# Taking the branch early, the first scores before the last back-turn, and attention's closing steps inside the second expert stage

## The chip, the cores and the metric

The kernel runs on one NeuronCore of a Trainium2 chip. The metric is device time in microseconds (us) of one execution; the kernel before took a median of 905.53 us over 3 runs (903.57 to 906.29).

## The reference

A macaron block on x of shape (4, 1024, 128), float32 throughout: a mixture of experts, attention, and the same mixture of experts again.

```python
x = x + 0.5 * ffn(layernorm(x), Wr, br, W1, b1, W2, b2)   # 8 experts, top 2 of softmax gates, hidden 512, relu
x = x + attn(layernorm(x), Wq, Wk, Wv, Wo, qn_w, kn_w)    # 16 heads of 8, rms norm on q and k, full softmax over 1024
x = x + 0.5 * ffn(layernorm(x), Wr, br, W1, b1, W2, b2)
```

Per expert stage, token rows are routed to two of eight experts: `y = relu(x W1[i] + b1[i]) W2[i] + b2[i]`, weighted by the gate. The 4096 tokens are 32 tiles of 128 rows.

## The kernel before, in words

Each engine has its own instruction list, written out by hand; semaphores join them.

**Opening.** VectorE (DVE) takes layer norm statistics (`look`, `scales`, `apply`), routes the tiles in groups (`FIRST`: 4, 8, 8 and 12 tiles; `SECOND`: 16, 8 and 8), and works out for each group where its rows go (`place` writes `dest`) and which expert each step serves (`plan`, `assign`). ScalarE (ACT) writes the normalised rows and empties the turned ones. GpSimd (POOL) scatters a group's rows to DRAM in expert order, two indirect DMAs per tile (L808). `constants` prepares the q and k weights and also sets `unbounded`, a flag that is 1 only where a q/k weight product is so large that softmax needs a running maximum; the semaphore `bounded` says that it is there.

**Expert stages.** `experts(f)`, f = 0 or 1, has NST = 39 steps of 256 rows on each engine. In step n TensorE (PE) turns the input of the next step (`turn`, L1478), does the W1 matmuls ("h", 8 of them, L1499), turns the output of the step before back (`back`, L1487), and does the W2 matmuls into bank 6 (L1514). ACT does the relu (L1391), fetches the next weights (L1383) and adds the bias (L1396); DVE copies what was turned in (`turned`, L1055 and L1058) and back (`rows`, L1065); POOL sends finished rows to DRAM (`send`, L816, two per step); SP loads rows. Beside each step stand items of the plans: `BESIDE[f][n]` holds routing work for the later groups, and in stage one `PREFIX.blocks[n]` holds the preparation of attention's first batch. Before the last group's rows SP blanks the ends of the experts' regions.

**Attention.** `attend` has 32 blocks K (batch, 4 heads, half the queries) of 8 steps c. In a step PE does `scores(K, c)` (L1600, four matmuls into two pairs of banks out of three), ACT two exponentials (L1418, 128x1024 each), and PE two steps behind `values` (L1614) into bank 6. The plan `FAST` puts items beside them: an item `(kind, n, step)` is issued by PE after the values of that step, and emptied by DVE in the order of the list. `split t` and `turn_qk t` make q and k of tile t: POOL `normalise` (L835, L837), DVE `split` (L1128 to L1131), PE `turn_qk` (L1539), DVE copy (L1149). `scores(0, c)` needs `turn_qk` of tile c. `evac_o` (L1090) empties bank 6 after a block, and `values` of the next block wait for it. `turn_o`, `turn_a4` and `wo2` carry the output through Wo into X. Exponentials write to the same memory (`arena`) that holds the experts' weights, inputs and hidden rows.

**The branch.** Each engine asks for `unbounded` between stage one and attention and takes either `attend(GENERAL)` or `attend(FAST)`:

```python
eng.wait_ge(bounded, 1)
far = eng.value_load(unbounded[0:1, 0:1], min_val=0, max_val=1)
with eng.If(far > 0):
    attend(GENERAL)
with eng.Else():
    attend(FAST)
```

These inputs take FAST. PE issues eight transposes (L1701) just ahead of it. Around attention the order is: the last back-turn `back(38)`, branch, `scores(0, 0)`; and at the end the last values, `evac_o`, `turn_o`, `turn_a4`, two `wo2`, DVE's signal `attended`, `place_biases(1)`, ACT's two gates, its first fetch, and only then h of the second stage's step 0.

Of the kernel before, what the change touches and what calls it, by code (L numbers as in the profile page):

```python
# [12 lines left out]
P = 128  # L13
# [169 lines left out]
GATES = {(0, 0): FIRST[0].ph, (0, 1): FIRST[1].ph, (0, 2): FIRST[2].ph, (0, 3): FIRST[3].ph, (1, 12): SECOND[2].ph}  # L183
SOON = 4
CLOSED = 22
EARLY = 4
DVE_NORM = (0, 1, 10, 11)
# [55 lines left out]
def fast_plan():  # L243
# [9 lines left out]
    for K in range(NB + 1):  # L253
# [3 lines left out]
        evac = [("evac_o", K - 1, None)] if 1 <= K <= NB else []  # L257
        turn_o = [("turn_o", K - 1, 2)] if 1 <= K <= NB else []
# [67 lines left out]
        if K == NB:  # L326

            items = evac + [("turn_o", K - 1, 0), ("turn_a4", n, 0), ("wo2", n, 0), ("wo2", n + 2, 0)]
# [4 lines left out]
    return plan  # L333


def general_plan():

    plan = []
    for b in range(BATCH):
# [3 lines left out]
        if b == 0:  # L343
            items += combines(range(BT, TILES))
# [8 lines left out]
    plan[-1] += norm(SECOND[2].quads[0] - TILES // 4, "rnorm")  # L353
# [3 lines left out]
def routes():  # L357
# [11 lines left out]
    def plan(G):  # L369
# [11 lines left out]
              [[("r_turn", r, 0)] + norm(7, "rnorm"), [("plan", SECOND[1].ph, None), ("router", r, 0)],  # L381
               [("r_turn", r + 1, 0), ("assign", SECOND[1].ph, None)], [("router", r + 1, 0)], pick(SECOND[2].ph),
               places(SECOND[2]), plan(SECOND[2])[:1], [], plan(SECOND[2])[1:], [],
               [("gates", SECOND[0].ph, None), ("gates", SECOND[1].ph, None)], [], [], [], [("gates", SECOND[2].ph, None)]]]
# [8 lines left out]
FAST = Plan(fast_plan(), lambda i, kind, n: 6 + i % 2 if kind in ("turn_a4", "wo2") and n >= NB - 4 else 7, PREFIX)  # L393
# [20 lines left out]
def build(nc, x_in, wq, wk, wv, wo, qn, kn, wr, br, w1, b1, w2, b2, out):  # L414
# [3 lines left out]
    with ExitStack() as ctx:  # L418
# [360 lines left out]
        def _(pool):  # L779
# [60 lines left out]
            def beside(items, pl, alink):  # L840
                for kind, n, _ in items:
                    if kind == "sums":
                        square(pl, n)
                    elif kind == "split":
                        normalise(n, alink)
                    elif kind == "place":
                        scatter(PHASES[n])

            def attend(pl, alink):
# [5 lines left out]
            sent = 0  # L855
            for n, items in enumerate(PREFIX.blocks):
                if items:

                    for sent in range(sent, sent_by(n)):
                        send(0, sent)  # L860
                    sent = sent_by(n)
                    beside(items, PREFIX, link)
            for n in range(sent, NST):
                send(0, n)
            branch(pool, lambda pl: attend(pl, Link(pool, pool_alink)))
# [8 lines left out]
        def _(dve):  # L874
# [175 lines left out]
            def experts(f):  # L1050
# [17 lines left out]
                turned(0)  # L1068
                for n in range(NST):
# [4 lines left out]
                    if (f, n + 1) in LATER:  # L1074
                        turned(n + 1)
                    aside(ROUTES, BESIDE[f][n], link)
                    if f == 0:
                        aside(PREFIX, PREFIX.blocks[n], link)
                rows(NST - 1)
# [54 lines left out]
            def empty(pl, kind, n, link):  # L1134
# [28 lines left out]
                elif kind == "wo2":  # L1163
                    ins = dve.tensor_tensor(X[:, n:n + 2, :], src[:, 0:2 * D].rearrange("p (t d) -> p t d", d=D),
                                            X[:, n:n + 2, :], ALU.add)
                elif kind == "wo":
# [63 lines left out]
            def aside(pl, items, link):  # L1230

                for kind, n, step in items:
# [29 lines left out]
                    elif kind == "assign":  # L1262
                        assign(n, link)
                    elif kind == "gates":
# [4 lines left out]
            def attend(pl):  # L1269
                alink.at = 0  # L1270

                dve.wait_ge(w_full, NST)
                for items in pl.blocks:
# [3 lines left out]
                dve.sem_inc(attended, 1)  # L1277

# [4 lines left out]
            def constants():  # L1283

                dve.tensor_copy(ident_h[:, :], ident[:, :])
# [7 lines left out]

                link(dve.tensor_scalar(power[:, :].bitcast(I32), reach[:, :].bitcast(I32), 23, 23,
# [431 lines left out]
```

## Time and profile before

| | us |
|---|---|
| median of 3 runs (lowest, highest) | 905.53 (903.57, 906.29) |
| the profiled execution | 903.94 |
| its span, first to last instruction | 902.1 |
| PE busy | 789.3 (87%) |
| ACT busy | 751.2 (83%) |
| DVE busy | 464.4 (51%) |
| POOL busy | 334.7 (37%) |

Busy times of an engine are for the whole span; the three parts have different limits, so they are to be read by stretch. The granted TensorE clock was 0.983 on the average.

### The profile page before, as it was taken

How to read it: one execution, taken by the hardware profiler on the slowest of the kernel's cores; microseconds unless marked ns; L12 is line 12 of the kernel's file. 1: busy time of each engine (PE TensorE's matmuls, PEld its weight loads, DVE VectorE, ACT ScalarE, POOL GpSimd, SP SyncE). 2: the span in 40 equal slices, each digit the busy share in tenths (PEclk: the TensorE clock that was granted, in tenths of full speed). 3: DMA queues.
4: the chain of work that ended last, by engine and by line, in shares of the span. 5: the costliest groups of instructions: out<-in, count | busy, mean ns of one | idle time of the engine just before them, and what ended most of it. 6: DMA issues, size and time to landing. Idle time of an engine off the chain costs nothing.

```text
span 902.1 us, 16518 instructions
## 1 busy us (share of the span) xinstructions
PE 789.3 (87%) x5457; PEld 420.3 (47%) x5457; DVE 464.4 (51%) x1749; ACT 751.2 (83%) x1028; POOL 334.7 (37%) x403
## 2 busy tenths in 40 slices
PE   4599999999689888999898989998789789999993
PEld 3478788887212222222222212322113168888882
DVE  7876422678565565326555454344433466522355
ACT  3348788865699989999999999999999847888882
POOL 2777777647301110002100111000760525775443
PEclk9999999999899999999999999999999979999997
DMA  8633433430110000000000000032111112432543
GB/s 240 150 81 93 130 87 87 118 91 12 49 48 1 1 2 1 1 1 1 1 1 1 1 1 1 1 120 68 51 45 25 37 36 63 127 98 78 159 127 99
DMA packets 65097, 52.77 MB, mean 58 GB/s; under 512 B 7846, under 2 KB 58839, under 8 KB 65008
## 3 DMA queue, kind: packets, MB, share of 16 engines
q1 hardware_dynamic: 55920, 34.73, 14.2%
q0 software_dynamic: 9088, 16.94, 5.8%
q8 instruction: 46, 0.75, 0.4%
q14 instruction: 43, 0.35, 0.1%
HBM read 29.56 MB, written 23.90 MB: 59 GB/s over the span
## 4 chain that ended last, share of the span: by engine, by line
PE 47%; ACT 26%; issue 12%; DVE 10%; POOL 2%; DMA 2%; SPq 1%; ACTq 0%; POOLq 0%; DVEq 0%
ACT arena L1418 25%; PE psum L1499 12%; PE psum L1514 12%; PE psum L1614 7%; PE psum L1600 3%; PE psum L1533 3%; PE psum L1576 2%; PE psum L1478 2%; POOL sorted_x L808 2%; PE psum L1487 2%; PE psum L1544 1%; PE psum L1571 1%; DMA xs<-sorted_x 1%; PE psum L1539 1%; DVE prod L1310 0%
## 5 line engine op out<-in xcount | busy, mean ns | idle before, releaser
L1418 ACT ACTIVATE arena<-psum 128x1024 f32<-128x1024 f32 x512 | 473.5, 1129 | 19.9 <-PE psum L1600 19.6
L1614 PE MATMUL psum<-arena,V 128*16 128x512 f32 x2048 | 270.8, 601 | 5.7 <-DVE oT L1090 5.1
L808 POOL DMA_INDIRECT sorted_x<-XN,dest x128 | 124.0, 969 | 145.8 <-DVE dest L969 108.3
L1391 ACT ACTIVATE arena<-psum,arena 128x256 f32<-128x256 f32 x312 | 138.1, 474 | 27.9 <-PE psum L1499 27.5
L1499 PE MATMUL psum<-arena 128*128 128x256 f32 x624 | 150.1, 384 | 1.3 <-DVE arena L1058 0.6
L1514 PE MATMUL psum<-arena 128*128 128x256 f32 x624 | 148.5, 381 | 0.0
L1600 PE MATMUL psum<-weights 32*128 32x512 f16 x1024 | 101.2, 386 | 50.0 <-ACT arena L1418 44.0
L816 POOL DMA_INDIRECT chosen_y<-own,y_at x108 | 105.8, 979 | 75.0 <-DVE own L1065 49.8
L1499 PEld LDWEIGHTS psum<-arena 128*128 128x128 f32 x624 | 113.6, 192 | 16.1 <-issue 2.5
L1514 PEld LDWEIGHTS psum<-arena 128*128 128x128 f32 x624 | 113.2, 191 | 13.0
L1600 PEld LDWEIGHTS psum<-weights 32*128 32x128 f16 x1024 | 25.9, 91 | 192.6 <-ACT arena L1418 168.3
L1383 ACT ACTIVATE arena<-weights 128x1029 f32 x78 | 82.9, 1063 | 17.7 <-issue 14.8
L825 POOL TENSOR_TENSOR sq<-qk 128x256 f32<-128x256 f32 x32 | 19.8, 618 | 203.4 <-DVE V L1144 203.4
L1090 DVE COPY oT<-psum 128x512 f32<-128x512 f32 x32 | 22.1, 691 | 87.6 <-PE psum L1614 87.0
L1396 ACT ACTIVATE arena<-psum,arena 128x256 f32<-128x256 f32 x78 | 37.0, 474 | 33.4 <-PE psum L1514 32.9
L1614 PEld LDWEIGHTS psum<-arena,V 128*16 128x16 f32 x2048 | 33.5, 94 | 66.1 <-issue 47.7
L835 POOL TENSOR_TENSOR qh<-qk,rs 128x256 f32<-128x256 f32 x32 | 20.3, 633 | 109.9 <-DVE stack L1131 85.6
L816 POOL DMA_INDIRECT chosen_y<-arena,y_at x48 | 47.1, 981 | 20.3 <-issue 11.7
L1065 DVE COPY own<-psum 128x256 f32<-128x256 f32 x54 | 22.9, 423 | 56.3 <-PE psum L1487 56.1
L1055 DVE SCALAR_TENSOR_TENSOR y_at<-xs,code 128x2 int32<-128x2 f32 x78 | 18.1, 232 | 62.1 <-PE psum L1478 61.7
L1041 DVE SCALAR_TENSOR_TENSOR X<-weights,gate,X 128x128 f32<-128x128 f32 x128 | 42.7, 355 | 4.4 <-DMA weights<-chosen_y 2.1
L1149 DVE TENSOR_SCALAR weights<-psum 128x512 int32<-128x512 int32 x32 | 22.1, 691 | 29.3 <-PE psum L1539 29.0
(176 smaller groups left out, 761.2 us busy)
## 6 DMA issues: line engine op xcount, KB each, us to landing
xs<-sorted_x SPq DMA_DIRECT2D x78, 130.0 KB, 2.2
weights<-in_L_ffn_W_dram SPq DMA_DIRECT2D x2, 2048.0 KB, 9.1
weights<-in_L_ffn_W_dram SPq DMA_DIRECT2D x16, 256.0 KB, 6.8
weights<-chosen_y SPq DMA_DIRECT2D x4, 1024.0 KB, 5.6
sorted_x<-zeros SPq DMA_DIRECT2D x23, 130.0 KB, 3.1
X<-in_L_attn_x_dram SPq DMA_DIRECT2D x8, 256.0 KB, 4.5
sorted_x<-XN,dest POOLq DMA_INDIRECT x128, 2.4
weights<-chosen_y SPq DMA_DIRECT2D x1, 2048.0 KB, 8.5
```

The costliest lines, as they stand in the source:

```text
L808: pool.indirect_dma_start(xs_dram, bass.IndirectOffsetOnAxis(ap=dest[:, k, i:i + 1], axis=0), XN[:, i, :], None).then_inc(scattered[G.g], 16)
L816: pool.indirect_dma_start(y_dram, bass.IndirectOffsetOnAxis(ap=y_at[:, n, j:j + 1], axis=0), ys[N % YSLOTS][:, j, :], None, bounds_check=2 ...
L1041: ins = dve.scalar_tensor_tensor(out=X[:, t, :], in0=chosen[f][:, at, k, :], scalar=gate[k][:, t:t + 1], in1=X[:, t, :], op0=ALU.mult, op1 ...
L1383: act.activation(wbuf[:, N % 2, 0:WUSED], weights[f][:, bass.ds(at, WUSED)], ACT.Copy)\
L1391: act.activation(hid[:, N % 2, c, :], bank[c][:, 0:ST], ACT.Relu, bias=wbuf[:, N % 2, B1_AT + c:B1_AT + c + 1]).then_inc(relu_done, 1)
L1396: act.activation(yt[:, N % 2, :], bank[6][:, 0:ST], ACT.Identity, bias=wbuf[:, N % 2, B2_AT:B2_AT + 1]).then_inc(yt_full, 1)
L1418: act.activation(probs[:, u % PSLOTS, :], psum[:, at:at + 2, :].rearrange("p b n -> p (b n)"), ACT.Exp, scale=UNSCALE).then_inc(exp_done, 1)
L1499: pe.matmul(bank[c][:, 0:ST], wbuf[:, N % 2, c * P:(c + 1) * P], xst[:, N % 2, :], start=True, stop=True).then_inc(h_full, 1)
L1514: mm = pe.matmul(bank[6][:, 0:ST], wbuf[:, N % 2, W2_AT + c * D:W2_AT + (c + 1) * D], hid[:, N % 2, c, :], start=(c == 0), stop=(c == HC - 1))
L1533: mm = pe.matmul(dst[:, 0:3 * D], xa[:, n % 2 * P:(n % 2 + 1) * P], w_qkv[:, :], start=True, stop=True)
L1600: mm = pe.matmul(bank[to], kT[b % 2][rows, g, c * P:(c + 1) * P], qT[b % 2][rows, g, half * 512:(half + 1) * 512], start=True, stop=True)
L1614: mm = pe.matmul(bank[6][32 * j:32 * j + VW, :], V[:, b % 2, c, 4 * g + j, :], probs[:, u % PSLOTS, j % 2 * 512:(j % 2 + 1) * 512], start= ...
```

## The change

1. **Branch.** PE and ACT take the branch in the opening: PE after its first transposes, ACT after `empty_turn(2)`, each ahead of work that waits for `scales`. POOL takes it in stage one ahead of `send(0, 21)`, DVE ahead of step 14 (`FORK`). The rest of each engine's list stands in both arms. SP keeps its own branch. For this DVE computes the flag earlier: `reaches` (four linked operations and the flag) stands ahead of `look(22, 32)`. The eight transposes go.
2. **Attention's start.** `scores(0, 0)` stands ahead of `back(38)`. The `turn_qk` of tiles 4 to 7 move from steps 1 to 4 to steps 3 to 6. POOL's last send, `send(0, 38)`, comes after the `normalise` of tile 5.
3. **Attention's end.** PE turns the second stage's first input before the last values. `evac_o(31)`, `turn_o`, `turn_a4` go into step 0 of stage two and one `wo4` for the two `wo2` into step 1. `attended` isn't waited for; `place_biases(1)` moves to block 28; gates 0 and 1 come after steps 0 and 1.
4. **Routing beside stage two.** `r_turn` and `router` of quad 14 (the first of the third group) move into attention's last block; the items of the first ten steps are spread anew, so that the third group's `place` stands at step 7 instead of 5, its `plan` and `assign` at steps 8 and 9 instead of 6 and 8. `SOON` goes from 4 to 6: POOL does six sends ahead of the third group's scatter.

```diff
-GATES = {..., (1, 12): SECOND[2].ph}
-SOON = 4
+GATES = {..., (1, 0): SECOND[0].ph, (1, 1): SECOND[1].ph, (1, 12): SECOND[2].ph}
+SOON = 6
+FORK = 14
...
-                items += [("split", t, None), ("turn_qk", t, t - EARLY + 1)]
+                items += [("split", t, None), ("turn_qk", t, t - EARLY + 3)] + [("send", NST - 1, None)] * (t == EARLY + 1)
...
-                items = evac + turn_o + turn_a + wo + part
+                items = evac + turn_o + turn_a + wo + part + [("r_turn", r + 6, 5), ("router", r + 6, 7)]
...
+        if K == 28:
+            items.append(("biases", 1, None))
...
+    return plan + [[("evac_o", NB - 1, None), ("turn_o", NB - 1, 0), ("turn_a4", NB - 4, 1), ("wo4", NB - 4, 2)]]
...
-              [[("r_turn", r, 0)] + norm(7, "rnorm"), [("plan", SECOND[1].ph, None), ("router", r, 0)],
-               [("r_turn", r + 1, 0), ("assign", SECOND[1].ph, None)], [("router", r + 1, 0)], pick(SECOND[2].ph),
-               places(SECOND[2]), plan(SECOND[2])[:1], [], plan(SECOND[2])[1:], [],
+              [[], plan(SECOND[1])[:1], norm(7, "rnorm")[:2], norm(7, "rnorm")[2:] + plan(SECOND[1])[1:],
+               [("r_turn", r + 1, 0)], [("router", r + 1, 0)], pick(SECOND[2].ph), places(SECOND[2]),
+               plan(SECOND[2])[:1], plan(SECOND[2])[1:], [],
...
# DVE
             aside(ROUTES, ROUTES.blocks[4], link)
+            reaches()
             look(22, TILES)
...
-            experts(0)
-            branch(dve, attend)
-            dve.wait_ge(w_again, 16 * (1 + E))
-            place_biases(1)
-            experts(1)
+            experts(0, None, 0, FORK)
+            at = link.at
+            branch(dve, lambda pl: stages(pl, at))
...
# ACT, experts
+                act.wait_ge(bias_in, f + 1)
+                if f and pl is FAST:
+                    act.wait_ge(pv_done, BT * NB - 2)
...
# PE, experts
+                    if n == 0 and closing:
+                        pe.wait_ge(exp_done, 2 * BT * NB)
...
+                    if n == 0:
+                        fills(pl, closing, 0)
+                    elif n == 1:
+                        fills(pl, closing, 2)
+                    elif n == 2 and f:
+                        pe.wait_ge(aux_read, len(pl.event))
...
-                back(NST - 1)
+                if f == 0 and pl is FAST:
+                    scores(0, 0)
+                back(f, NST - 1)
...
# PE, attend
                     if K == NB - 1:
-                        for c in range(BT - LAG, BT):
-                            values(K, c)
-                fills(pl, pl.blocks[NB + 1])
+                        values(K, BT - 2)
+                        pe.wait_ge(exp_done, 2 * BT * NB - 2)
+                        turn(1, 0)
+                        values(K, BT - 1)
```

## Rows read from the trace of the kernel before

**Rows 1.** The page, costliest groups: the exponentials (columns as on the page).
```profile
L1418 ACT ACTIVATE arena<-psum 128x1024 f32<-128x1024 f32 x512 | 473.5, 1129 | 19.9 <-PE psum L1600 19.6
```
**Rows 2.** The chain that ended last, 20 to 56 us (start, us, what).
```profile
28.89 2.04 DVE prod L1310 x10
...
51.74 0.96 POOL sorted_x L808
```
**Rows 3.** Timeline of DVE: first operation of `reaches`, and the one after its last.
```profile
40.57 0.16 DVE L1287 TENSOR_TENSOR w<-w 128x8 f32<-128x8 f32 x1
...
41.36 0.14 DVE L1294 TENSOR_SCALAR pos_i<-pos_i 128x1 int32<-128x1 int32 x1
```
**Rows 4.** Timeline of ACT and PE, waits in the opening and in stage one.
```profile
35.18 3.19 ACT L1425 ACTIVATE XN<-X,shift,rout 128x128 f32<-128x128 f32 x8 [16.55 <-DVE shift L1321]
...
35.82 3.08 PE L1571 MATMUL psum<-ident,XN 128*128 128x128 f32 x8 [8.84 <-ACT XN L1425]
...
76.81 0.43 PE L1478 MATMUL psum<-ident,xs 128*128 128x128 f32 x2 [0.66 <-DMA xs<-sorted_x]
```
**Rows 5.** Timeline of DVE: the inputs of steps 14 and 15 of stage one.
```profile
113.36 0.22 DVE L1055 SCALAR_TENSOR_TENSOR y_at<-xs,code 128x2 int32<-128x2 f32 x1 [1.28 <-PE psum L1478]
...
117.26 0.22 DVE L1055 SCALAR_TENSOR_TENSOR y_at<-xs,code 128x2 int32<-128x2 f32 x1 [1.52 <-PE psum L1478]
```
**Rows 6.** Timeline of all engines from stage one into attention.
```profile
223.73 0.47 ACT L1396 ACTIVATE arena<-psum,arena 128x256 f32<-128x256 f32 x1 [1.97 <-PE psum L1514]
...
224.97 0.99 POOL L816 DMA_INDIRECT chosen_y<-own,y_at  x1 [0.30 <-issue]
...
225.65 0.42 DVE L1065 COPY own<-psum 128x256 f32<-128x256 f32 x1 [0.21 <-DVE rs L888]
...
228.87 0.40 PE L1600 MATMUL psum<-weights 32*128 32x512 f16 x4 [2.39 <-issue]
229.30 3.77 ACT L1418 ACTIVATE arena<-psum 128x1024 f32<-128x1024 f32 x4 [5.10 <-PE psum L1600]
...
230.83 0.62 POOL L835 TENSOR_TENSOR qh<-qk,rs 128x256 f32<-128x256 f32 x1 [1.73 <-issue]
...
232.08 0.65 DVE L1128 CAST stack<-qh 128x256 f16<-128x256 f32 x1 [6.00 <-POOL qh L837]
```
**Rows 7.** Timeline of ACT: exponentials 8 and 9, and those from 10 on.
```profile
241.03 1.94 ACT L1418 ACTIVATE arena<-psum 128x1024 f32<-128x1024 f32 x2 [0.74 <-PE psum L1600]
...
243.71 9.27 ACT L1418 ACTIVATE arena<-psum 128x1024 f32<-128x1024 f32 x10 [0.74 <-PE psum L1600]
```
**Rows 8.** Busy time by stretch (length, busy and count per engine, granted clock, DMA share).
```profile
230.00:234.00 4.00, 0.47 (x4) 0.16 (x5) 1.74 (x4) 3.07 (x4) 2.25 (x4) 0.58 0.21 40
```
**Rows 9.** Timeline of PE: `values` at the lower clock, right after that stretch.
```profile
235.49 1.91 PE L1614 MATMUL psum<-arena,V 128*16 128x512 f32 x8
```
**Rows 10.** Timeline of DVE: `evac_o` of block 0.
```profile
251.74 0.69 DVE L1090 COPY oT<-psum 128x512 f32<-128x512 f32 x1 [0.20 <-PE psum L1614]
```
**Rows 11.** Timeline from attention into stage two.
```profile
717.57 1.05 PE L1614 MATMUL psum<-arena,V 128*16 128x512 f32 x8 [0.51 <-ACT arena L1418]
...
722.33 2.07 PE L1558 MATMUL psum<-w_o,aT 128*128 128x128 f32 x8 [0.79 <-DVE aT L1162]
...
727.16 3.75 PE L1499 MATMUL psum<-arena 128*128 128x256 f32 x8 [0.63 <-DVE arena L1058]
...
733.91 1.89 PE L1499 MATMUL psum<-arena 128*128 128x256 f32 x8
```
**Rows 12.** Timeline of stage two: a `router`, the third group's scatter and `assign`, step 10's h.
```profile
746.68 0.96 PE L1576 MATMUL psum<-wr_sb,xt 128*128 128x8 f32 x8
...
758.88 0.96 POOL L808 DMA_INDIRECT sorted_x<-XN,dest  x1 [3.75 <-DVE dest L969]
...
768.04 0.88 DVE L1020 TENSOR_TENSOR stack<-ends,pos 128x704 f32<-128x704 f32 x1
...
774.52 1.89 PE L1499 MATMUL psum<-arena 128*128 128x256 f32 x8
```

More of the change, by code:

```diff
@@ L352, in general_plan @@
         plan.append(items)
-    plan[-1] += norm(SECOND[2].quads[0] - TILES // 4, "rnorm")
+    n = SECOND[2].quads[0]
+    plan[-1] += norm(n - TILES // 4, "rnorm") + [("r_turn", n, 0), ("router", n, 0)]
     return plan
@@ L854, in _ @@
                 scatter(G)
[L855 to L863, printed above, removed]
+            for n in range(sent_by(begin)):
                 send(0, n)
-            branch(pool, lambda pl: attend(pl, Link(pool, pool_alink)))
+            at = link.at
+            branch(pool, lambda pl: stages(pl, at))
             for n in range(SOON):
@@ L1066, in rows @@
                         .then_inc(ys_full, 1)
-                turned(0)
-                for n in range(NST):
+                closing = pl.blocks[NB + 1] if f and pl is FAST else []
+                if first == 0:
+                    turned(0)
+                    aside(pl, closing[0:1], alink)
+                for n in range(first, last):
                     if n + 1 < NST and (f, n + 1) not in LATER:
@@ L1272, in attend @@
                 dve.wait_ge(w_full, NST)
+                if pl is FAST:
+                    for items in pl.blocks[:NB + 1]:
+                        aside(pl, items, alink)
+                    return
                 for items in pl.blocks:
@@ L1277, in attend, with stages @@
                 dve.sem_inc(attended, 1)
+                dve.wait_ge(w_again, 16 * (1 + E))
+                place_biases(1)
+            def stages(pl, at):
+                link.at = at
+                experts(0, pl, FORK, NST)
+                attend(pl)
+                experts(1, pl, 0, NST)
+                for t in range(CLOSED, TILES):
+                    combine(1, t)
             dve.memset(bank[6], 0.0)
@@ new lines, in back, with experts @@
+            def back(f, n):
+                N = f * NST + n
+                pe.wait_ge(yt_full, N + 1)
+                if N:
+                    pe.wait_ge(ys_full, N)
+                for j in range(SUB):
+                    mm = pe.transpose(bank[5][:, j * P:(j + 1) * P], yt[:, N % 2, j * P:(j + 1) * P],
+                                      ident[:, :])
+                mm.then_inc(o_full, 1)
+            def experts(f, pl):
+                closing = pl.blocks[NB + 1] if f and pl is FAST else []
+                if not closing:
+                    turn(f, 0)
@@ L1558, in fill @@
                         mm = pe.matmul(dst[:, j * D:(j + 1) * D], aT[:, n % 4 + j, :], w_o[:, :], start=True, stop=True)
+                elif kind == "wo4":
+                    pe.wait_ge(aux_read, pl.event["turn_a4", n] + 1)
+                    for j in range(4):
+                        mm = pe.matmul(dst[:, j * D:(j + 1) * D], aT[:, j, :], w_o[:, :], start=True, stop=True)
                 elif kind == "wo":
```

164 lines of the change are left out of this document (91 added, 73 removed).

## The prediction

> **What bounds the kernel now.** First the costliest groups: 512 exponentials take 473.5 us and wait 19.9 us in all [rows 1], so the middle of the kernel, some 488 us, belongs to ACT, and only the edges of that stretch can be won. The two expert stages belong to PE: inputs come every 3.90 us [rows 5]. Then the chain that ended last, in order of time. In the opening it runs through DVE's statistics of the last tiles at 28.89, ACT and PE to the third group's scatter at 51.74 [rows 2]; POOL then works without a pause, and PE waits for the first rows of that scatter, 0.66 us at 76.81 [rows 4]. Last the timeline of both changes of stage. Into attention: the last bias ends at 224.20 and the first exponential starts at 229.30, after eight transposes and a 2.39 us gap on PE that no event explains, the branch; after four exponentials ACT is starved again until 243.71, waiting for the q and k of tiles 4 to 7 [rows 6, 7]. Out of it: the last exponential ends at about 717.5, and h of step 0 starts at 727.16, at 3.75 us instead of 1.89 [rows 11].
>
> **The opening.** Four linked DVE operations and the flag move ahead of `look(22, 32)`. From the first to the operation after the last they take 41.36 - 40.57 = 0.8 us [rows 3]. Their inputs are there: they stand behind transposes of weights that wait for the same loads. DVE isn't relieved by it on the chain, since the chain leaves DVE for ACT right after `scales` and returns with the routing [rows 2]: all that follows, `dest` of the third group, its scatter, and the steps that wait for it [rows 4], comes 0.8 us later. I take the whole 0.8; the ends are 0 (DVE's later wait for PE swallows it) and 1.2.
>
> **The branches.** PE and ACT ask for the flag at about 29.7, when they have 8.84 and 16.55 us of waiting [rows 4] that lasts until 35. The gap seen on PE was 2.39 us, on POOL 1.73 [rows 6]; both fit, cost 0. DVE branches behind step 13's work, at about 115.7. It would be back at 118.1 and copy step 15's input in 0.6 us, by 118.8; PE wants that buffer empty when it turns the next, at 117.26 + 3.90 - 0.4 = 120.8 [rows 5]. Two us of slack: cost 0, up to a branch of 4.4 us. POOL's is ahead of `send(0, 21)`, with a ring of twelve buffers between it and PE: 0. Without the cover each would cost its 1.7 to 2.4 us once.
>
> The Trainium skill (Runtime: NRT & Kernel Launch, "Instruction fetch mechanics") says that a taken branch breaks the sequential prefetch and makes the engine wait for a DMA fetch of the target. It prices the gap neither way; by that rule the gap moves with the branch and isn't lost, which is the reading above, and the trace agrees as far as 2.39 and 1.73 us of unexplained idle stand just there.
>
> **Into attention.** `scores(0, 0)` can start when the last W2 ends, 223.7, so the first exponential follows the bias, at 224.25 instead of 229.30: 5.05 us. `scores(0, 1)` waits until DVE has done `rows(38)`, 225.65 + 0.42 = 226.07 [rows 6]; exponentials 2 to 7 then run from 226.6 to about 232.2 at 0.93 each (3.77 for four), since their q and k are ready and no `turn_qk` stands before them any more. Now the tiles. POOL has sent row group 37 at 225.96 and goes to `normalise(4)` at once, not at 230.83 [rows 6]; the split can start at 227.4 instead of 232.08 and ends at 229.2. But `turn_qk(4)` now stands behind `scores(0, 3)` and `values(0, 1)`, which wait for exponential 4, so PE reaches it at about 230.9. Its copy ends at 232.3, 3.4 us ahead of the old 235.7. From there the chain is DVE, PE, DVE for each tile, and takes 243.71 - 241.03 = 2.68 us a tile as before [rows 7]: tile 7 is there at 240.3 instead of 244.1, so DVE has gained 3.8, while ACT starts exponential 14 at 240.8 instead of 243.71 + 4 x 0.93 = 247.4, a gain of 6.6.
>
> ACT can't keep the 6.6. Behind tile 7 DVE works through additions and a norm without a gap and reaches `evac_o(0)` at 251.74 just as PE has the block ready (it waited 0.20) [rows 10]. With DVE 3.8 earlier and PE 6.6 earlier, `evac_o(0)` comes 2.6 late, `values(1, 0)` wait for it, scores behind them, and ACT idles until both have the same shift: 3.8 us. This is the stall that takes the old one's place.
>
> The clock lowers it. PE had 1.00 before and after, but 0.58 in 230 to 234, after it had done nearly nothing for four us [rows 8], and `values` took 1.91 us right after it [rows 9] where 1.05 is usual [rows 11]. In the changed kernel PE is as idle from 224.8 to 227.6, then busier. At the lower level (1.2 GHz) `values(0, 1)` add 0.9 and `turn_qk(4)` 0.4 to the path: 3.8 - 1.3 = 2.5. Between 2.5 and 3.8 the rows don't decide; I take the middle, 3.1. The ends for this part are 1.5 (low clock for another two tiles) and 6.6 (DVE no bound).
>
> The Trainium skill (TensorE: Matmul & The Clock Gate, "What's actually happening") has the throttled clock as the default, released by activity. By it the eight removed transposes are a loss and the 2.5 is to be taken; the sum would end 0.6 higher. The rows speak less clearly: with the transposes in place the clock fell all the same.
>
> **Out of attention.** Let T = 717.5 be the end of the last exponential. Before: step 0's h at T + 9.6, step 1's at 733.91 = T + 16.4 [rows 11]. After: two items of quad 14 stand in the last block. `r_turn` waits for a norm that DVE ends at about 713.1, 0.6 after PE arrives, and delays T by 0.6; `router` is 0.96 [rows 12] ahead of the last but one values, 1.0 more for PE. The last values (1.05) end at T + 2.7 instead of T + 1.1; one `turn` 0.4; ACT's fetch (1.06 us, allowed from exponential 507 on) is over by then; h of step 0 starts at T + 3.1. No idle stretch, so no low clock: h 1.9, `turn_o` 0.6, W2 1.95, `turn_a4` 0.6, `turn` 0.4 (two transposes are 0.43 [rows 4]): step 1's h at T + 3.1 + 5.4 = T + 8.5. Gain 16.4 - 8.5 = 7.9. `evac_o(31)` and the copies of `turn_o` and `turn_a4` lie beside h and W2, none of which need them; without that cover they would cost the 9.6 us gap again. Gates add 0.3 us to ACT, which has that free in a step.
>
> From step 1's h to step 10's it took 774.52 - 733.91 = 40.6 us. Added: `wo4` in step 1, eight matmuls at 2.07 us in a stretch of low clock [rows 11], 1.4 taken. Gone: one `router`, 1.0. DVE: `plan` and `assign` of the third group stood two steps apart, and `assign`, 5.6 us from 768.04 [rows 12], still made PE wait 1.2. Now it follows `plan` (4.1 us) in the next step and can start about 1.2 later in its step: +1.2. `assign` of the second group now shares step 3 with half a norm, another +0.3. Sum +1.9. Stage two wins 7.9 - 1.9 = 6.0; ends 3.5 (DVE piles up in steps 1 to 4, another 2.5) and 8.5 (the T delay and the assign term are nothing).
>
> The third group's scatter starts 7.8 us later relative to the steps: 758.88 + 7.8 + 16 x 1.27 = 787.0 [rows 12, 6], and its rows are wanted by step 16's `turn`, 774.52 + 6 x 3.90 - 0.4 = 797.5. Some 5 us are left after loading. POOL is as many sends behind afterwards as before. Cost 0. `place_biases(1)` in block 28: 0.35 us of DVE under exponentials, 0.
>
> **Sum.** 0.8 - 3.1 - 6.0 = -8.3. The profiled execution took 903.94, its span is 902.1; that gives 895.6. The median of the runs shown is 1.6 higher; from it 897.2. I take 896.5, between them.
>
> **Rivals.** (a) *The opening keeps ACT's gain.* If DVE has slack in blocks 0 and 1 that I don't see, 6.6 stay instead of 3.1: 893. For it: DVE is busy for only half the span; against it: the wait of only 0.20 [rows 10]. (b) *DVE becomes the bound at the edges.* Low clock at the start and piled-up routing in steps 1 to 9: 1.5 and 3.5 are won, 0.8 lost, 4.2 in all: 900.5. For it: most of what moved into the gaps is DVE's. (c) *Slower: the clock stays low.* The transposes that kept PE active are gone. If the granted clock stays at its lower level in the first blocks, two exponentials (1.86 us) face scores of 0.6 and values of 1.91, 2.5 us: 0.65 a step lost. It decides from the thirteenth step on (8.3 / 0.65); two blocks at that level make 906. Against it: before, the clock came back within a few us of steady work. (d) *It doesn't do what it says.* A branch may cost more where it now stands: a DVE branch over 4.4 us, or PE's and ACT's later than 35 us; up to 3 us come back on stage one: 899.5, inside the range.
>
> **Chances.** Forecast 0.62 (894 to 898.8), (a) 0.15, (b) with (d) 0.17, (c) and any other loss 0.06. Range 891.5 to 901. A change under 0.3% (2.7 us) can't be told from none here. Faster 0.93, same 0.03, slower 0.04.
>
> **What would show it.** Third scatter's first DMA at about 52.5; no gap at DVE's branch that reaches PE; the first exponential right behind the last bias; then a new ACT wait of about 2.5 us near the first steps of block 1, released through `evac_o(0)`; h of step 0 about 3 us behind the last exponential at 1.9 us; a wait of over 2 us for DVE around step 10. I am wrong if ACT's waits in attention fall by 5 us and none appears in block 1, if PE's wait in stage one grows, or if the clock is low in a stretch of attention beyond the first block.

## The result, and the profile after

The kernel after takes 897.83 us in the median (895.61 to 899.03, 5 runs), the kernel before 904.97 (903.57 to 906.29, 5 runs): a ratio of 0.9915 [0.9896, 0.9935]. The forecast was 896.5. The profiled execution took 897.83, its span is 896.0, against 902.1: 6.1 us less, where the sum of the prediction had 8.3. The three parts came out as +1.4, -0.4 and -7.1; forecast were +0.8, -3.1 and -6.0.

**Opening.** The chain of the kernel after, with columns as in [rows 2] (start, us, what):

```profile
28.72 0.18 DVE w L1327
...
35.62 0.19 DVE shift L1364
35.81 0.66 issue
36.47 0.25 ACT XN L1470
```

DVE's `shift` is 0.65 late, as forecast, but ACT starts 1.29 us later than the 35.18 of [rows 4]: 0.66 us in which it waits for nothing that the profile shows. Its branch stands there. PE and POOL follow, and so does the transfer of the third group's first rows (timeline; [rows 2] had 51.74, [rows 4] had 76.81):

```profile
37.84 2.35 PE L1635 MATMUL psum<-ident,XN 128*128 128x128 f32 x8 [11.03 <-ACT XN L1470]
...
53.02 0.97 POOL L810 DMA_INDIRECT sorted_x<-XN,dest  x1 [3.22 <-DVE dest L979]
...
78.12 0.44 PE L1521 MATMUL psum<-ident,xs 128*128 128x128 f32 x2 [1.11 <-DMA xs<-sorted_x]
...
120.49 0.22 DVE L1065 SCALAR_TENSOR_TENSOR y_at<-xs,code 128x2 int32<-128x2 f32 x1 [3.35 <-issue]
```

**Into attention.** The same timeline as [rows 6, 7, 9, 10], of all engines:

```profile
225.12 0.47 ACT L1439 ACTIVATE arena<-psum,arena 128x256 f32<-128x256 f32 x1 [1.97 <-PE psum L1570]
225.49 1.93 ACT L1463 ACTIVATE arena<-psum 128x1024 f32<-128x1024 f32 x2
...
229.76 1.91 PE L1680 MATMUL psum<-arena,V 128*16 128x512 f32 x8
...
233.99 1.03 PE L1599 MATMUL psum<-ident_h,stack 128*128 128x128 f16 x8
235.06 0.69 DVE L1169 TENSOR_SCALAR weights<-psum 128x512 int32<-128x512 int32 x1 [4.64 <-PE psum L1599]
...
243.20 0.69 DVE L1169 TENSOR_SCALAR weights<-psum 128x512 int32<-128x512 int32 x1 [0.83 <-PE psum L1599]
...
251.26 0.68 DVE L1110 COPY oT<-psum 128x512 f32<-128x512 f32 x1
252.00 1.80 PE L1680 MATMUL psum<-arena,V 128*16 128x512 f32 x8 [2.48 <-DVE oT L1110]
...
255.43 3.77 ACT L1463 ACTIVATE arena<-psum 128x1024 f32<-128x1024 f32 x4 [3.61 <-PE psum L1666]
...
272.14 5.77 ACT L1463 ACTIVATE arena<-psum 128x1024 f32<-128x1024 f32 x6 [1.36 <-PE psum L1666]
```

The first exponential follows the bias at once, and the forecast stall is there: `values(1, 0)` wait 2.48 us for `evac_o(0)`, and ACT 3.61 behind them. But the copy of tile 4 starts at 235.06, where it was before as well, and the same six exponentials start at 272.14 that started at 271.15. The clock (busy time by stretch, the column before the last two is the granted clock, columns as in [rows 8]):

```profile
227.00:230.00 3.00, 1.19 (x12) 0.42 (x16) 1.75 (x4) 2.38 (x4) 2.68 (x6) 0.71 0.01 0
230.00:234.00 4.00, 4.00 (x21) 0.28 (x14) 0.42 (x2) 3.56 (x4) 3.04 (x4) 0.50 0.01 0
...
253.00:256.00 3.00, 3.00 (x20) 0.98 (x16) 0.55 (x2) 0.57 (x1) 0.00 (x0) 0.57 0.00 0
```

In attention's first two blocks it falls twice, each time after PE has waited: at the stage's edge and behind the stall at 252.

**Out of attention.** PE from the last block into the second stage (timeline, answers to [rows 11, 12]):

```profile
713.90 1.12 PE L1635 MATMUL psum<-ident,XN 128*128 128x128 f32 x4 [0.38 <-DVE XN L915]
...
721.37 1.89 PE L1549 MATMUL psum<-arena 128*128 128x256 f32 x8
...
725.92 1.89 PE L1549 MATMUL psum<-arena 128*128 128x256 f32 x8
...
764.80 1.89 PE L1549 MATMUL psum<-arena 128*128 128x256 f32 x8
...
770.66 0.41 PE L1521 MATMUL psum<-ident,xs 128*128 128x128 f32 x2 [2.02 <-DVE arena L1068]
770.90 3.54 PE L1549 MATMUL psum<-arena 128*128 128x256 f32 x8
...
882.76 0.44 PE L1530 MATMUL psum<-ident,arena 128*128 128x128 f32 x2 [0.56 <-ACT arena L1439]
```

PE doesn't stop behind the last exponential (719.16), its clock stays at 1.00 from 717 to 734, and step 1's h starts 6.8 us behind it where it was 16.4. In step 11 PE waits 2.02 us for DVE, the clock falls, and h takes 3.54.

For the experiments, six moments of every kernel's profiled execution, read from timelines (us). E0, E14 and E44 are the starts of exponentials 0, 14 (first of the eighth tile) and 44 (in block 2), some of them counted on inside a group at 0.93 each; T is the end of the last one; then h of step 1, and the last back-turn.

```
                      E0     E14    E44       T      h1    last | E0-E44 T-h1 T-last
before            229.30  247.43 277.14  717.52  733.91  888.85 |  47.84 16.4 171.3
after             225.49  244.38 278.13  719.16  725.92  882.76 |  52.64  6.8 163.6
1 start undone    227.33  248.37 279.61  721.86  728.62  883.99 |  52.28  6.8 162.1
2 end undone      224.84  243.74 277.49  718.53  730.59  884.31 |  52.65 12.1 165.8
3 warm            225.75  242.60 278.92  721.30  728.06  883.35 |  53.17  6.8 162.1
4 flag early      225.18  244.07 277.82  719.76  726.52  881.54 |  52.64  6.8 161.8
5 norm split      226.22  245.03 275.05  717.56  724.32  879.47 |  48.83  6.8 161.9
6 split + warm    224.72  241.57 271.57  711.57  718.33  875.23 |  46.85  6.8 163.7
7 apart           225.40  242.25 277.51  719.89  726.65  881.08 |  52.11  6.8 161.2
8 four edits      224.51  241.37 269.75  711.48  718.30  872.81 |  45.24  6.8 161.3
9 four + warm     223.25  240.09 268.47  709.11  715.93  870.23 |  45.22  6.8 161.1
10 four, end und. 223.60  241.46 269.84  710.85  726.68  880.03 |  46.24 15.8 169.2
11 four, turns -2 223.51  242.63 270.72  711.31  718.13  872.41 |  47.21  6.8 161.1
12 four, turns -1 223.85  241.26 269.39  709.98  716.80  870.91 |  45.54  6.8 160.9
```

Kernels 1 to 4, 5 to 8 and 9 to 12 were each timed on one chip with the kernel before (904.81, 904.13 and 905.21); between these sets the ratios are compared. From E44 to T the kernels run nearly the same code, and yet it takes 440.0 (6) to 442.5 us (5). So single traces can't be compared across that stretch to better than 2.5 us, and the readings below are taken on one side of it. What the expectations call "block 2's first exponential" is number 38, at 272.14 in the kernel after; 271.15 before.

### The profile page after: what moved, and what is told of

It is laid out like the page before. It is cut to its first block, busy times and chain, and to the rows that moved or that the text cites. A ratio compares the mean times of both kernels' runs of the same rounds, so it can differ in the third digit from the quotient of the medians.

```text
span 896.0 us, 16490 instructions
## 1 busy us (share of the span) xinstructions
PE 787.1 (88%) x5441; PEld 416.9 (47%) x5441; DVE 464.5 (52%) x1748; ACT 751.5 (84%) x1028; POOL 335.4 (37%) x403
## 4 chain that ended last, share of the span: by engine, by line
PE 47%; ACT 24%; DVE 12%; issue 11%; POOL 2%; DMA 2%; SPq 1%; ACTq 0%; POOLq 0%; DVEq 0%
ACT arena L1463 24%; PE psum L1549 12%; PE psum L1570 11%; PE psum L1680 8%; PE psum L1666 4%; PE psum L1593 3%; PE psum L1640 2%; POOL sorted_x L810 2%; PE psum L1521 2%; PE psum L1530 1%; PE psum L1604 1%; PE psum L1635 1%; DVE X L1051 1%; DMA xs<-sorted_x 1%; PE psum L1599 1%
```

## The experiments

**1 and 2: which part of the change pays.** The first puts back the order at the start of attention, and leaves the branch early:

```diff
-  ("turn_qk", t, t - EARLY + 3)] + [("send", NST - 1, None)] * (t == EARLY + 1)
+  ("turn_qk", t, t - EARLY + 1)]
...
-                if f == 0 and pl is FAST:
-                    scores(0, 0)
                 back(f, NST - 1)
+                if f == 0 and pl is FAST:
+                    scores(0, 0)
```

> The changed kernel with only attention's start put back: scores(0, 0) behind back(38), turn_qk of tiles 4 to 7 at steps 1 to 4, the last send ahead of attention. The branches stay early. Theory A (what the two traces suggest): the new start is worth only about 0.4 us, since VectorE and the lower clock eat it; but here the branch gap stays away too, so the first exponential comes only some 2 us later than in the changed kernel and block 1 starts 0 to 1 us later: 897 to 899 us. Rival B (the forecast): the start is worth about 3 us, of which the branch is at most half: 899.5 to 901 us.

Measured 897.10 (895.76 to 899.34), ratio 0.992 [0.9905, 0.9935], no different from the kernel after. The first exponential is 1.84 us later, E44 1.48, and the last back-turn 1.2: ACT waits 5.06 us at 236.16 but not at `evac_o(0)`. While the stall at `evac_o(0)` and the low clock stand, the order of this part is worth nothing that can be measured: what it brings at E0 is spent in the same blocks. A holds, B falls. What `scores(0, 0)` ahead of `back(38)` is worth by itself, with the stall gone, no run shows.

The second puts back the closing steps in one piece, the last turn behind the last values, and DVE's wait for them:

```diff
-                closing = pl.blocks[NB + 1] if f and pl is FAST else []
+                closing = []
...
                         values(K, BT - 2)
-                        pe.wait_ge(exp_done, 2 * BT * NB - 2)
-                        turn(1, 0)
                         values(K, BT - 1)
+                fills(pl, pl.blocks[NB + 1])
```

> The changed kernel with only attention's end put back: turn of the first input, evac_o, turn_o, turn_a4 and wo4 all ahead of the second stage's first h, and the wait for them. Biases, gates, the routing items and the early weight fetch stay as changed. Theory A: the end carries nearly the whole gain, 7 us or more against before: 903.5 to 905.5 us. Rival B (the forecast's split, 6 for the end with its routing and 3 for the start): 901.5 to 903 us. In both h of step 0 starts 7 to 9 us behind the last exponential, at the lower clock.

Measured 902.61 (899.39 to 904.01), ratio 0.9973 [0.9957, 0.9988]: 4.8 us lost. That lies in B's 901.5 to 903 and below A's 903.5 to 905.5. Both theories expected the lower clock at the end of attention, which this trace doesn't show: h of step 0 starts 8.3 us behind the last exponential, at 1.89 us. The profiled execution is the fastest of the six, 899.39, and shows why they differ among themselves. Two rows of PE and one of the clock, first this execution:

```profile
723.85 1.13 PE L1624 MATMUL psum<-w_o,aT 128*128 128x128 f32 x8 [0.88 <-DVE aT L1182]
...
726.81 1.89 PE L1551 MATMUL psum<-arena 128*128 128x256 f32 x8
```
```profile
724.00:727.00 3.00, 1.63 (x13) 1.42 (x14) 1.25 (x3) 0.00 (x0) 1.05 (x2) 1.00 0.13 44
```

then kernel 10, with the same instructions at this place:

```profile
716.23 2.05 PE L1624 MATMUL psum<-w_o,aT 128*128 128x128 f32 x8 [0.88 <-DVE aT L1182]
...
720.31 3.62 PE L1551 MATMUL psum<-arena 128*128 128x256 f32 x8
```
```profile
717.00:720.00 3.00, 1.84 (x9) 1.47 (x9) 1.25 (x3) 0.00 (x0) 1.01 (x2) 0.50 0.13 44
```

The waits for `evac_o`, `turn_o` and `turn_a4` are the same 0.91, 0.77 and 0.88 us; in one execution the clock stays at 2.4 GHz, in the other it falls to 1.2. So T to h1 is 12.1 or 15.8 (16.4 before). The order alone is worth 12.1 - 6.8 = 5.3 us by step 1, the clock another 3.7 when it falls.

**3: extra matmuls against the low clock.** Six 128-column matmuls into a free bank behind the last back-turn, five more behind `scores(0, 1)`:

```diff
+                if f == 0 and pl is FAST:
+                    busy(6)
...
+                        if K == 0 and c == 1:
+                            busy(5)
```

> The changed kernel with eleven more transposes of the identity on TensorE, six behind back(38) and five behind scores(0, 1), where it waits anyway. Nothing reads them. Theory A, the clock: the granted clock stays at 1.00 from 224 to 238 us, values(0, 0) and values(0, 1) take 1.05 instead of 1.91 us and turn_qk(4) 0.6 instead of 1.03; tile 4 is there 2 us earlier, evac_o(0) as well, block 1 starts 1.5 to 2 us earlier: 895.5 to 896.5 us. Rival C: VectorE's chain of splits alone sets evac_o(0), the clock stands beside it: within 0.5 us of the changed kernel.

Measured 897.52 (892.13 to 898.89; five of the six lie above 897.1), ratio 0.9915 [0.9895, 0.9935]: nothing that can be measured. The clock is 1.00 from 224 to 238, and E0 to E14 takes 16.85 us instead of 18.89, so the low clock cost 2.04 us there. `evac_o(0)` comes 1.78 us earlier with it, and the rest of the way takes the gain:

```profile
249.48 0.68 DVE L1110 COPY oT<-psum 128x512 f32<-128x512 f32 x1
250.22 1.91 PE L1686 MATMUL psum<-arena,V 128*16 128x512 f32 x8 [2.48 <-DVE oT L1110]
...
269.41 1.82 PE L1686 MATMUL psum<-arena,V 128*16 128x512 f32 x8 [1.66 <-DVE oT L1110]
...
272.86 5.84 ACT L1463 ACTIVATE arena<-psum 128x1024 f32<-128x1024 f32 x6 [2.81 <-PE psum L1672]
```
```profile
253.00:256.00 3.00, 3.00 (x15) 0.55 (x14) 0.55 (x2) 1.94 (x2) 0.00 (x0) 0.52 0.02 5
```

PE waits for both output copies as long as in the kernel after (2.48 and 1.66 us), but behind the first the low clock lasts longer, and behind `evac_o(1)` it falls where the kernel after kept it (`values` at 1.05, below). ACT then waits 3.72 us instead of 3.61 at number 22, 0.77 at number 24, where the kernel after waits not at all (0.15 at 26), and 2.81 instead of 1.36 at number 38. E44 is no earlier. So C has the time right and the reason wrong (the chain of splits does not hold `evac_o(0)`), and A is right up to `evac_o(0)` and wrong on the time. Why the clock fell deeper here is open.

**4: the flag's steps in DVE's idle time.**

```diff
             look(two, 16)
+            reaches()
             aside(ROUTES, ROUTES.blocks[2], link)
...
-            reaches()
             look(22, TILES)
```

> The changed kernel with reaches (the flag) some 9 us earlier, behind look(12, 16), where VectorE waits 0.7 us for TensorE. Theory A: ScalarE's branch, asked for at 29.4 us while the weights are still being loaded, ended only at 36.4 and is 0.66 us of the loss in the opening; the four operations are the rest. Asked for 9 us earlier it ends before scales: the third group's scatter starts at 51.7 instead of 53.0, and the whole is 1.2 to 1.4 us faster, about 896.5 us. Rival D: the 0.66 us is no branch but ScalarE's own start, and only the operations' 0.5 to 0.7 us come back; or the flag's inputs land later than 20 us, and the wait moves onto the chain: slower.

Measured 895.91 (895.21 to 896.62), ratio 0.9903 [0.989, 0.9917]. The four operations run from 20.25 on, and the chain is that of before:

```profile
34.97 0.19 DVE shift L1364
35.16 0.03 issue
35.18 0.50 ACT XN L1470
```

The third group's `dest` is back at 51.29 (52.57 after), as A had it. Not only the 0.65 us of DVE are gone but also the gap on ACT. With the flag late the gap was 0.66, 0.92, 0.12, 0.18 and 0.41 us in the kernel after and kernels 1, 2, 3 and 5, and none in kernels 6 and 7; with it early there is none in any of kernels 4 and 8 to 12. Where there is a gap, ACT starts its first work behind the branch 6.4 to 7.3 us after the flag (29.4), between 35.8 and 36.8. In time this kernel by itself can't be told from the kernel after (the intervals of the ratios overlap). Over the traces the difference shows: E0 is 224.72 to 226.22 with the flag late (after, 2, 3, 5 to 7) and 223.25 to 225.18 with it early (4, 8 to 12), 1.4 us apart in the mean, though not all on one chip. PE's gap at the edge of attention was 2.39 [rows 6]. While ACT branches (27 to 40) the DMA engines were busy for 0.82 of the time in the kernel after. Over the seven traces with the flag late the gap roughly goes with that share: 0.92 us at 0.87 (1), 0.66 at 0.82 (after), 0.41 at 0.83 (5), 0.18 at 0.78 (3), none at 0.78 and 0.76 (6, 7), 0.12 at 0.75 (2). That busy DMA engines held up the fetch fits, but no run took them away.

**5: the stall at `evac_o(0)`.** The second half of norm(2) behind it:

```diff
-            items += sum(add, []) + part
+            items += sum(add, []) + part[:2]
         elif K == 1:
-            items = evac + turn_o + ...
+            items = evac + norm(2)[2:] + turn_o + ...
```

> The kernel after, with the second half of norm(2) moved on VectorE from behind attention's block 0 to behind the first output copy evac_o(0), that is into block 1. Theory A (VectorE is late at the block edge: evac_o(0) starts at 251.26 because the twelve small steps and four normalisations of norm(2), 4 us, stand ahead of it, PE idles 2.48 us for it and TensorE's clock falls to 0.57): evac_o(0) moves to some 249, the 3.61 us wait of ScalarE at 255.43 shrinks below 1 us, block 2's first exponential comes 1.5 to 3 us earlier, and the time is 895 to 896.5. Rival B (the wait only moves: block 1's projections on VectorE then run late and ScalarE waits there or at block 2's edge for the same time): ScalarE's wait at 255 goes, another of 2 to 3 us appears by 275, and the time is 897 to 898.5.

Measured 893.79 (892.96 to 894.55), ratio 0.9879 [0.986, 0.9897], below the 895 to 896.5 of theory A; B falls. The wait for `evac_o(0)` and what it did to the clock:

```profile
250.45 1.05 PE L1680 MATMUL psum<-arena,V 128*16 128x512 f32 x8 [0.28 <-DVE oT L1110]
```

2.48 us have become 0.28, `values` take 1.05 and not 1.80, and ACT works from 245.03 to 258.21 without a wait. E0 to E44 takes 48.83 instead of 52.64: 3.8 us. The work did not come back as a wait up to E44. Of the 3.8 us, 2.2 are the wait, and most of the rest is `values` and what follows them at the full clock. No run took the one away without the other.

**6: the edits of 3 and 5 together.**

> Both the extra 128-column matmuls on TensorE's free bank (six ahead of the first scores, five behind each pair of the first steps, as in the kernel of the earlier run with them alone) and norm(2)'s second half behind evac_o(0). Theory A (the matmuls alone brought tile 8's first exponential 1.8 us forward, 242.60 against 244.38, and the wait for evac_o(0) gave it back): with that wait gone both gains stand: block 2's first exponential at some 269 to 270 where the kernel after has 272.14, and the time is 893.5 to 895.5, below that of the split alone. Rival B (VectorE has no slack at all between 225 and 272, so whatever comes early waits at block 2's edge): the same time as the split alone within 0.5 us.

Measured 891.82 (890.34 to 893.58), ratio 0.9866 [0.9844, 0.9888]. The 2.0 us of the clock now stay: E0 to E44 46.85 against 48.83, number 38 at 265.58. In time it is 2.0 below kernel 5 by the medians, but the runs are spread (890.34, 890.59, 893.05, 893.58) and the intervals of the ratios overlap, so that B falls by the trace and not by the time. A's direction holds; its 893.5 to 895.5 and its 269 to 270 for number 38 were both too late. In this trace the clock also fell in the second stage (h at 763.33 takes 3.26), as in the kernel after.

**7: the third group's `plan` and `assign` a step apart.**

```diff
-               plan(SECOND[2])[:1], plan(SECOND[2])[1:], [],
+               plan(SECOND[2])[:1], [], plan(SECOND[2])[1:],
```

> The kernel after, with the third routed group's plan step and its assign step one second-stage step further apart. Theory A (VectorE cannot do the group's count, plan and assign within one 3.90 us step, PE waits 2.02 us at 770.66 behind it, and in some runs its clock falls there and h11 takes 3.54 instead of 1.89): the wait at h11 shrinks under 0.5 us and the time is 894.5 to 896. Rival B (the wait comes from the DMA and the pool engine's chain behind the plan, so a later assign only makes the third group's own load late): the second stage's tail waits for the third group's weights or rows instead and the time is 897 to 900.

Measured 893.14 (892.79 to 896.28), ratio 0.9881 [0.9861, 0.9902]. PE:

```profile
774.28 0.41 PE L1521 MATMUL psum<-ident,xs 128*128 128x128 f32 x2 [1.00 <-DVE arena L1068]
774.53 1.71 PE L1549 MATMUL psum<-arena 128*128 128x256 f32 x7
```

The wait is 1.00 instead of 2.02, not under 0.5. T to the last back-turn is 161.2; with the wait of 2.02 it is 161.8 to 162.1 when the clock holds (1 and 3 to 5) and 163.6 when it doesn't (after, 6). So the edit is worth 0.6 to 0.9 us, and 1.7 more in the executions whose clock would fall. The median moved by more than that (4.7 us, 3.1 by the ratios). The profiled execution is one of the two longer ones of five (896.16, 896.28; the others 892.79 to 893.14), so what sets those three apart was not seen. Its trace shows something else: the instructions of the kernel after in attention's first blocks, and another clock:

```profile
227.00:230.00 3.00, 1.28 (x16) 0.39 (x16) 1.80 (x5) 2.38 (x4) 2.68 (x6) 1.00 0.01 0
230.00:234.00 4.00, 2.76 (x34) 0.82 (x26) 1.41 (x4) 3.55 (x4) 2.96 (x4) 1.00 0.01 0
```
```profile
241.07 0.69 DVE L1169 TENSOR_SCALAR weights<-psum 128x512 int32<-128x512 int32 x1 [0.83 <-PE psum L1599]
```

Tile 7 is copied at 241.07, 2.1 us ahead of the kernel after, with no instruction there changed. At number 28 all of it is still there (259.37 against 261.51), at E44 only 0.6 us. It goes at `evac_o(1)`, for which PE waits 1.66 us in both; first this kernel, then the kernel after:

```profile
268.00 1.82 PE L1680 MATMUL psum<-arena,V 128*16 128x512 f32 x8 [1.66 <-DVE oT L1110]
...
271.45 5.85 ACT L1463 ACTIVATE arena<-psum 128x1024 f32<-128x1024 f32 x6 [2.81 <-PE psum L1666]
```
```profile
270.14 1.05 PE L1680 MATMUL psum<-arena,V 128*16 128x512 f32 x8 [1.66 <-DVE oT L1110]
```

Here the clock falls behind that wait, and ACT waits 2.81 us at number 38 instead of 1.36. Of the profiled executions without extra matmuls, two (7 and 8) have 1.00 throughout from 227 to 234, the nine others (before among them) a low clock in it; of the three with them all have 1.00.

**8: four edits together**: 4, 5 (norm(3) split in the same way), 7, and the row turn of the last block a step later:

```diff
-                ... + part + [("r_turn", r + 6, 5), ("router", r + 6, 7)]
+                ... + part + [("r_turn", r + 6, 6), ("router", r + 6, 7)]
```

> Four edits together on the kernel after: the flag's steps ahead of the last look (so that ScalarE's branch is asked earlier, as in the run with that alone, 895.91), norm(2)'s and norm(3)'s second halves behind evac_o(0) and evac_o(1), the third group's plan and assign one step apart, and the turn of rows in the last block one step later (0.55 us of ScalarE's wait at 715.39). Theory A (the four waits are independent): 1.3 + 1.5 to 3 + 1.5 to 2.5 + 0.5 us off 897.8, so 890.5 to 893. Rival B (only the flag's 1.3 to 1.9 us stands, the other waits return elsewhere): 895.5 to 897.

Measured 888.14 (887.91 to 888.63), ratio 0.9821 [0.9806, 0.9836]. By the ratios kernels 4, 5 and 7 bring 1.1, 3.3 and 3.1 us alone, and this one 8.5: the gains add up, and it came out below A's 890.5 to 893. With norm(3) split the wait of 1.36 us at number 38 goes too, and PE reaches T without the 0.55 of the last block.

**9: with the extra matmuls as well.**

> The kernel with the four edits together (888.14 median, 887.91 to 888.63; its profiled run had TensorE's clock at 1.00 in every window from 224 to 236) with the extra 128-column matmuls around the first scores added. Theory A (the clock into attention is low in some runs and high in others, in the kernels without the extra matmuls 4 of 6 traces show 0.50 to 0.73 in 227 to 236 and 2 show 1.00; with them it is always high): the median is 0.5 to 1.5 us lower and no run lies above the other's fastest by more than 0.5: 886.6 to 887.6. Rival B (with norm(2) split and the flag's steps early the clock stays high without them): the same within 0.3 us.

Measured 885.44 (885.18 to 886.66), ratio 0.979 [0.9775, 0.9805], the fastest kernel of the study: 20 us below the kernel before, and lower than either theory had it. That it is below kernel 8 (the intervals lie side by side) is not shown to come from the matmuls: kernel 8's profiled execution had the clock at 1.00 by itself, and the two traces agree from E0 to E44 (45.24, 45.22). 1.26 us lie in stage one and 1.1 between E44 and T, where both have the same code.

**10: the end undone on top of the four edits.**

> The kernel with the four edits together, but with attention's closing steps back in one piece behind the last values and the last turn and the first of the second stage behind them, as in the kernel before. Theory A (the gain at the end is two things: about 4 us of work that lies beside waits, and 3 to 5 us of low clock while TensorE waits between 720 and 730, which some runs show and some don't): the median is 4.5 to 7.5 us above 888.1, at 892.5 to 895.5, the spread of the runs is over 3 us, and a trace shows either 1.00 in the 14 us behind the last exponential and 4 us lost, or 0.50 to 0.77 and 7 to 8 us lost. Rival B (only the work beside the waits counts, the clock being no part): 4 us, 892, with a spread as narrow as the 0.7 us of the kernel with the closing steps moved.

Measured 894.31 (892.16 to 895.12), ratio 0.9875 [0.9856, 0.9894]: 6.2 us above kernel 8 by the medians, 4.9 by the ratios. A's bounds for the time hold (its spread of over 3 us is missed by little, 2.96); its two terms are those shown under 2. The trace is one of low clock: T to the last back-turn 169.2 against 161.3, 7.9 lost. The start shows the clock's price once more: 0.57 in 227 to 230 and 17.86 us from E0 to E14, where kernel 8 with the same code has 1.00 and 16.86.

**11 and 12: are the later turns right?** `turn_qk(4 to 7)` two steps earlier (where they were before) and one step earlier:

```diff
-  ("turn_qk", t, t - EARLY + 3)] ...
+  ("turn_qk", t, t - EARLY + 1)] ...     # 12: t - EARLY + 2
```

> The kernel with the four edits together, but turn_qk(4 to 7) at steps 1 to 4 of attention's block 0, where the kernel before has them, and not at 3 to 6. Theory A (the change was right to set them later: split(4) on VectorE ends at about 229.5, so a turn at step 1 holds scores(0,2) behind it in TensorE's order for 1 to 2 us, and the low clock comes back): 889 to 892. Rival B (at steps 3 to 6 each turn, its 0.69 us copy and the scores behind it stand in one chain, 2.71 us a tile where two exponentials take 1.94, and ScalarE waits 0.54, 0.78, 0.78 and 0.78 us for it; two steps of room take that chain apart): up to 2.3 us less, 886 to 887.5.

> The same with turn_qk(4 to 7) at steps 2 to 5. Theory A (later is better): between the one at steps 1 to 4 and 888.1. Rival B (one step of room is enough for the 0.69 us copy and is behind split(4)'s end at 229.5): the four waits of 0.54 to 0.78 us fall below 0.3 each, 886 to 887.

Measured 888.28 (887.52 to 889.10), ratio 0.9819 [0.9804, 0.9834], and 886.09 (885.69 to 887.65), ratio 0.9797 [0.9782, 0.9813]. Two steps earlier PE stands before `scores(0, 2)` and waits:

```profile
228.57 1.01 PE L1599 MATMUL psum<-ident_h,stack 128*128 128x128 f16 x8 [2.54 <-DVE stack L1151]
```

E0 to E44 is 47.21 against 45.24: A's reason holds, though its 889 to 892 was too late. One step earlier it is 45.54, and the turns still wait 0.77 us each, for the split. B's reason is wrong in both: ACT's 0.74 to 0.78 us per tile stay at any step, since each tile's copy, split and turn hang together on DVE and PE. But its time for kernel 12, 886 to 887, came out. That kernel 12 is faster than 8 in time comes from the same two stretches as in 9. The traces of 8 and 12 differ in the clock, 1.00 and 0.59 in 227 to 230. Kernel 10 has the start of kernel 8 and a clock of 0.57 there, and takes 46.24 to E44: 0.7 more than kernel 12. So the change was right to set the turns later, and one step seems some 0.7 us better than its two, by one trace of each.

## Why the prediction was right, and where its steps were not

- **Opening: +0.8 forecast, +1.4 measured.** DVE's share was near, 0.65 us. "Both fit, cost 0" for the branches failed on ACT: the gap was taken from PE and POOL, 2.39 and 1.73 us [rows 6], and is up to 7.3 us on ACT at this place, counted from the flag, so the cover until 35 fell short by up to 0.9 us (kernel 1), and by nothing in kernels 6 and 7. DVE's branch behind step 13 shows as 3.35 us without event up to 120.49, longer than the 2.4 assumed, and PE has no wait behind it. The Trainium skill (Runtime: NRT & Kernel Launch, "Instruction fetch mechanics") has the target fetched by DMA. Kernel 4 agrees with it in that the gap goes when the flag comes earlier, and with no price for it.
- **Into attention: -3.1 forecast, -0.4 measured.** The mechanism was right as far as it went: exponential at once, DVE's chain of tiles, `evac_o(0)` late, an ACT wait in block 1. DVE's gain at clock 1.00 was forecast as 3.8; kernel 7 has 243.39 - 241.07 = 2.3, and stage one ended 1.4 later: 3.7. What was wrong is the size of the clock. Half of 1.3 us was taken, for `values(0, 1)` and `turn_qk(4)`, but `values(0, 0)` and the scores ran at the lower level too, and PE reached `turn_qk(4)` at 233.99 and not 230.9. It cost 2.04 to 2.1 us up to tile 7 (3 and 7 against after), and it fell again behind the new stall, where `values` and `turn_o` took 1.80 and 1.12 instead of 1.05 and 0.66 [rows 11 for the usual 1.05], which the prediction didn't have at all. 3.7 less 2.1 leaves 1.6, which is still there at `evac_o(0)` (0.5 us early with stage one 1.4 late, 1.9 in all); at number 38 it is 0.4. The place of that loss is the stretch of 0.57 at 253. Kernels 3 and 7 show that the 2.1 us would not have stayed either: they went behind the next waits, with the clock.
- **Out of attention: -6.0 forecast, -7.1 measured** (with 0.55 for the last block's wait inside it, as forecast). Step 1's h was put at T + 8.5 and came at T + 6.8. Step 0's came at T + 2.2 and not T + 3.1, since `router` was counted behind the last exponential and ran ahead of it; from there to step 1's it took 4.55 us and not 5.4, since the sum took whole durations (1.89 for h), where each next item starts before the last one has ended (1.73 behind the start of h). The -1.9 between step 1 and step 10 is right in sum and wrong in place: steps 1 to 10 took 38.9 us and not 40.6, and DVE's `plan` and `assign` were late at step 11, 2.02 us and 1.65 of clock. From step 1 to the last back-turn it is 156.8 against 154.9 before: 1.9.
- **Rivals.** (a) fell: the gain of ACT didn't stay. Kernels 5, 6 and 8, whose E44 lies 2.1, 5.6 and 7.4 us ahead of the kernel before, show that more of it can, with one or two halves of a norm moved. (b) was right on the start, where even less than its 1.5 us was won, and wrong on the end. (c) fell as a steady low clock: it was back at 1.00 by 236 in the kernel after. But one of the prediction's own signs of being wrong came true: the clock was low in a stretch of attention beyond the first block, at 253, and about 1.5 us went there. (d) happened at a fifth of its price, on ACT.
- The forecast of 896.5 lay 1.3 us under the median and the range held, but that is partly luck: 2.7 us too much gain at the start and 0.6 too little loss in the opening met 1.1 us too little gain at the end. In the traces the sum of 8.3 is 2.2 us too large, in the medians, which are 7.1 apart, 1.2.

## What to carry to other kernels

When a stall is taken away, look for the next instruction of the engine that is now ahead of the others, and see what stands before it in the other engine's order: here small DVE operations of 2.2 us in all, ahead of one copy, were worth 3.8 us, about half of what the change brought. Price a wait of TensorE at its length plus the work behind it at half clock, and as a chance, not a sum: the same instructions ran at either level in different executions, with 1 to 4 us between them. Expect what is won ahead of such a wait to be at stake again behind it, as in kernels 3 and 7. A flag that all engines branch on should be computed in the earliest idle time of its engine.

## What the runs showed of the hardware

- The clock's fall after a wait is not decided by the program alone. At the end of attention the same three waits left it at 1.00 (kernel 2) and at 0.50 (before and 10); at its start the same code gave 0.71 and 0.50 (after) and 1.00 (7); behind `evac_o(1)` the same wait of 1.66 us was followed by `values` at 1.05 us (after) and at 1.82 (3 and 7). The Trainium skill (TensorE: Matmul & The Clock Gate, "What's actually happening") has activity release the throttle; kernels 3, 6 and 9, with extra matmuls in the gaps, all had 1.00 there, which agrees. The same section calls the clock run-variable for one and the same kernel, and these traces agree with that too.
- A taken branch left PE idle for 2.39 us, POOL for 1.73, DVE for 3.35 and ACT for up to 7.3, counted from the flag to its next work (6.4 to 7.3 in the five traces with a gap, at most 6.4 in kernels 6 and 7), the last in the stretch with the DMA engines 0.82 busy in the kernel after.
